# Attention steps on one core: maxima on both sides of the value products, turns by transposes, shared clearings, jobs in other slots

## The edit

- In a double slot the order on TensorE becomes: both score pairs of the first slot, its maxima, all value products, the maxima of the second slot, its score pairs.
- Input, context and middle rows are kept so that two row groups lie side by side, 128 wide. A turn is nine transposes instead of eighteen products with the identity. The input is loaded by two transfers in pieces of 64 elements.
- The banks of a pair (operands, hidden values), and the three of a turn, are cleared by ScalarE and VectorE between them.
- The scale 1/4 moves from the queries into the exponential.
- Jobs take other slots. GpSimd takes the low part of the queries ahead of the first norm.

```diff
-MAX_TURNED_AT = {6: 0, 30: 1, 54: 2}
+MAX_TURNED_AT = {8: 0, 30: 1, 54: 2}
-CTX_TURNED_AT, MID_TURNED_AT = 4, 14
-PROJ_AT = {6: 0, 8: 1}
+CTX_TURNED_AT, MID_TURNED_AT = 6, 20
+PROJ_AT = {10: 0, 12: 1}
-HIDDEN_AT = {18: 0, 22: 1, 26: 2, 28: 3, 32: 4, 34: 5}
+HIDDEN_AT = {22: 0, 24: 1, 26: 2, 28: 3, 32: 4, 34: 5}
-MLP_OUT_AT = {40: 0, 44: 1, 46: 2, 50: 3, 52: 4, 58: 5}
-X_TURNED_AT, C_TURNED_AT = 10, 56
-QUERY_AT = {12: 0, 16: 1}
-KEY_AT = {20: 0, 24: 1}
+MLP_OUT_AT = {40: 0, 42: 1, 46: 2, 48: 3, 52: 4, 58: 5}
+X_TURNED_AT, C_TURNED_AT = 0, 56
+QUERY_AT = {2: 0, 4: 1}
+KEY_AT = {14: 0, 16: 1}
-Q_SPLIT_AT, K_SPLIT_AT, C_SPLIT_AT = 17, 25, 58
+Q_SPLIT_AT, K_SPLIT_AT, C_SPLIT_AT = 5, 17, 58
...
             def load_input(n):
-                sp.dma_start(x_in[:], state_d[slot_of_input(n)].rearrange("(p t) d -> p t d", t=T)).then_inc(x_loaded, 16)
+                rows = state_d[slot_of_input(n)].rearrange("(p l t) (c d) -> l p (t c) d", l=2, t=T // 2, d=LANE)
+                for half in range(2):
+                    sp.dma_start(x_in.rearrange("p t c f -> p (t c) f")[:, :, half * LANE:(half + 1) * LANE], rows[half]
+                                 ).then_inc(x_loaded, 16)
...
                 for c in range(DC):
                     bank = take(name, n, c)
-                    for t in range(3):
-                        for half in range(2):
-                            last = mm(job_ps[half * LANE:(half + 1) * LANE, bank, t * P:(t + 1) * P],
-                                      src[:, half * 3 + t, c * LANE:(c + 1) * LANE], ident[0:P, 0:P])
+                    for t in range(T // 2):
+                        last = nc.tensor.transpose(job_ps[:, bank, t * P:(t + 1) * P], src[:, t, c, :], ident[0:P, 0:P])
                     done.add(last)
...
                 if at == X_TURNED_AT:
-                    pe.wait_ge(x_loaded, 16 * (n + 1))
+                    pe.wait_ge(x_loaded, 32 * (n + 1))
                     turn_features("x", n, x_in)
...
                 for first in range(0, STEP_TILES, 2):
-                    for at in (first, first + 1):
-                        scores(n, at, 0)
-                        maxima(n, at)
-                        scores(n, at, 1)
-                        if at == first and n * STEP_TILES + at:
-                            values(*divmod(n * STEP_TILES + at - 2, STEP_TILES))
-                            values(*divmod(n * STEP_TILES + at - 1, STEP_TILES))
+                    scores(n, first, 0)
+                    scores(n, first, 1)
+                    maxima(n, first)
+                    if n or first:
+                        values(*divmod(n * STEP_TILES + first - 2, STEP_TILES))
+                        values(*divmod(n * STEP_TILES + first - 1, STEP_TILES))
+                    maxima(n, first + 1)
+                    scores(n, first + 1, 0)
+                    scores(n, first + 1, 1)
...
         def _(act):
...
+            def take_operand(name, n, m, bias):
+
+                bank = full(act, name, n, 2 * m + 1)
+                nc.scalar.activation(opT_view[:, m, HALF:S], job_ps[0:DM, bank, 0:HALF], ACT.Identity,
+                                     bias=bias[:, m:m + 1]).then_inc(bank_free[bank], 1)
...
-            def take_hidden(n, i):
-                m, half = divmod(i, 2)
-                bank = full(act, "hid", n, i)
-                nc.scalar.activation(hid[:, m, half * HALF:(half + 1) * HALF], job_ps[:, bank, 0:HALF], ACT.Identity,
+            def take_hidden(n, m):
+                bank = full(act, "hid", n, 2 * m + 1)
+                nc.scalar.activation(hid[:, m, HALF:S], job_ps[:, bank, 0:HALF], ACT.Identity,
                                      bias=bi_col[:, m:m + 1]).then_inc(bank_free[bank], 1)
...
+            def take_hidden(n, m):
+                bank = full(dve, "hid", n, 2 * m)
+                nc.vector.tensor_scalar(hid[:, m, 0:HALF], job_ps[:, bank, 0:HALF], bi_col[:, m:m + 1], None, ALU.add
+                                        ).then_inc(bank_free[bank], 1)
...
+                if n + 1 < STEPS:
+                    split_low(3 * n + 4)
                 if n:
-                    norm_rows(stats1, normed1, n - 1)
+                    norm_rows(stats1, normed1, n - 1, middle_rows)
                     middle_residual(n - 1)
                 if n + 1 < STEPS:
-                    split_low(3 * n + 4)
                     split_low(3 * n + 5)
```

More of the change, by code:

```diff
@@ L330 @@
 MAX_JOINED_AT = {4: 0, 28: 1, 52: 2}
-MAX_TURNED_AT = {6: 0, 30: 1, 54: 2}
-CTX_TURNED_AT, MID_TURNED_AT = 4, 14
-PROJ_AT = {6: 0, 8: 1}
+MAX_TURNED_AT = {8: 0, 30: 1, 54: 2}
+CTX_TURNED_AT, MID_TURNED_AT = 6, 20
+PROJ_AT = {10: 0, 12: 1}
 PROJ_TILES = ((0, 1), (2,))
-HIDDEN_AT = {18: 0, 22: 1, 26: 2, 28: 3, 32: 4, 34: 5}
+HIDDEN_AT = {22: 0, 24: 1, 26: 2, 28: 3, 32: 4, 34: 5}
 GELU_AT = KINDS_SLOTS + 1
-MLP_OUT_AT = {40: 0, 44: 1, 46: 2, 50: 3, 52: 4, 58: 5}
-X_TURNED_AT, C_TURNED_AT = 10, 56
-QUERY_AT = {12: 0, 16: 1}
-KEY_AT = {20: 0, 24: 1}
+MLP_OUT_AT = {40: 0, 42: 1, 46: 2, 48: 3, 52: 4, 58: 5}
+X_TURNED_AT, C_TURNED_AT = 0, 56
+QUERY_AT = {2: 0, 4: 1}
+KEY_AT = {14: 0, 16: 1}
 CV_AT = {GELU_AT: range(T // 2)}
-Q_SPLIT_AT, K_SPLIT_AT, C_SPLIT_AT = 17, 25, 58
+Q_SPLIT_AT, K_SPLIT_AT, C_SPLIT_AT = 5, 17, 58
 SQUARES_AT = 43
-MOMENTS1_AT, NORM1_AT, MOMENTS2_AT, NORM2_AT = 9, 11, 60, 64
-V_PLACED_AT = {2: 2, 50: 0, 62: 1}
 def max_slot(at):
@@ L430, in layers @@
         featT = sb("featT", [2 * LANE, DC, HALF])
-        ctxt = sb("ctx", [P, T, D])
+        ctxt, mid = (sb(n, [P, T // 2, DC, 2 * LANE]) for n in ("ctx", "mid"))
         partial = sb("partial", [P, 3, GH * DH])
         hid = sb("hid", [128, FM, S])
-        x_in = c_tok = sb("c_tok", [P, T, D])
+        c_tok = sb("c_tok", [P, T, D])
         v_next = sb("v_next", [P, T, D])
@@ L465, in layers @@
         job_ps = ctx.enter_context(nc.psum_tensor("la_job", [128, BANKS, 512], F32))
+        x_in = c_tok[:, :, :].rearrange("p t d -> p (t d)").rearrange("p (t c f) -> p t c f", c=DC, f=2 * LANE)
         opT_view = opT[0:DM, :].rearrange("p (m s) -> p m s", m=MT)
@@ L831, in tail_jobs @@
                     pe.wait_ge(normed1, T * (n + 1))
-                    turn_features("mid", n, x1)
+                    turn_features("mid", n, mid)
                 if at in HIDDEN_AT:
@@ L894, in copy_turned @@
             def copy_turned(name, n, dst, scale=1.0, bias=0.0):
-                for c in range(DC):
+                for c in range(0, DC, 2):
                     bank = full(act, name, n, c)
@@ L927, in tail, with projection @@
                 if at in HIDDEN_AT:
-                    for half in range(2):
-                        take_hidden(n, 2 * HIDDEN_AT[at] + half)
-            copy_turned("x", 0, xT)
+                    take_hidden(n, HIDDEN_AT[at])
+            def projection(n, at):
+                if at == X_TURNED_AT:
+                    copy_turned("x", n, xT)
+                if at in QUERY_AT:
+                    if QUERY_AT[at] == 0 and n:
+                        act.wait_ge(low_ready, 3 * n)
+                    take_operand("q", n, QUERY_AT[at], bq_col)
+                if at in KEY_AT:
+                    if KEY_AT[at] == 0:
+                        act.wait_ge(low_ready, 3 * n + 1)
+                    take_operand("k", n, KEY_AT[at], bk_col)
+            for at in range(STEP_TILES):
+                projection(0, at)
             for n in range(STEPS):
@@ L944, in _ @@
                                                  score_ps[0:P, 2 * pair:2 * pair + 2, 0:HALF], ACT.Exp,
-                                                 scale=-1.0 if at < KINDS_SLOTS else 1.0).then_inc(exp_done, 1)
+                                                 scale=-1.0 if at < KINDS_SLOTS else DH ** -0.5).then_inc(exp_done, 1)
                         if at == first and at % T == 0 and tile:
@@ L950, in _ @@
                             tail(n - 1, at)
-                        if n + 1 < STEPS and at == X_TURNED_AT:
-                            copy_turned("x", n + 1, xT)
+                        if n + 1 < STEPS:
+                            projection(n + 1, at)
             copy_out(STEPS * STEP_SPANS - 1)
@@ L980, in sum_squares, with copy_turned, take_operand @@
                                         ALU.add).then_inc(summed, 1)
[L982 to L987, removed]
+            def copy_turned(name, n, dst):
+                bank = full(dve, name, n, 1)
+                if name == "mid":
+                    nc.vector.tensor_scalar(dst[:, 1, :], job_ps[:, bank, 0:HALF], g1_col[:, 1:2], b1_col[:, 1:2],
+                                            ALU.mult, ALU.add).then_inc(bank_free[bank], 1)
+                else:
+                    nc.vector.tensor_copy(dst[:, 1, :], job_ps[:, bank, 0:HALF]).then_inc(bank_free[bank], 1)
+            def take_operand(name, n, m, bias):
+                bank = full(dve, name, n, 2 * m)
```

(62 more changed lines are left out.)

## The computation

```python
S, D, Dh, scale = 717, 192, 16, 1/4
q, k, v, c = heads(x @ Wq + bq), heads(x @ Wk + bk), heads(x @ Wv + bv), heads(x @ Wc + bc)
s1 = 1 - (c @ c.T) / (|c| |c|.T) + eye        # cosine kind
s2 = (q @ k.T) * scale                        # dot kind
p = 0.5 * softmax(s1) + 0.5 * softmax(s2)
ctx = p @ v
mid = layer_norm(ctx @ Wo + bo + x, g1, b1)
x = layer_norm(gelu(mid @ Wi + bi) @ Wo2 + bo2 + mid, g2, b2)
```

## Baseline

| | |
|---|---|
| time, median of 3 runs (lowest to highest) | 6831.54 us (6814.12 to 6834.12) |
| profiled execution: time, span | 6835.73 us, 6834.0 us |
| TensorE busy | 5770.4 us (84%) |
| ScalarE busy | 3993.5 us (58%) |
| VectorE busy | 3830.5 us (56%) |
| GpSimd busy | 2048.0 us (30%) |
| mean granted TensorE clock | 0.964 of full speed |

### Profiler output for the unedited kernel

The page is one execution under the profiler, slowest core; times in us unless marked ns, Lnnn a source line. Parts: engine busy times, 40 slices in busy tenths (PEclk is TensorE's granted clock), DMA queues, the critical chain, the costliest instruction groups (busy, mean ns, idle before and its releaser), DMA issues. The chain is left out here.

```text
span 6834.0 us, 122563 instructions
## 1 busy us (share of the span) xinstructions
PE 5770.4 (84%) x47453; PEld 3276.5 (48%) x47453; DVE 3830.5 (56%) x9094; ACT 3993.5 (58%) x5800; POOL 2048.0 (30%) x1574
## 2 busy tenths in 40 slices
PE   0488988888888888888888888888888888888699
PEld 0244455445545445444545444554445454444465
DVE  7565555555555555555555555555555555554244
ACT  0166666666666666666656666666666666666110
POOL 3222333323333233232333323323333332232200
PEclk9899999999999999999999999999999999999776
DMA  3533222333343322232343332223243333321101
GB/s 116 124 66 70 50 54 57 67 74 70 70 78 63 70 50 55 55 78 63 70 82 66 63 70 57 53 61 66 63 85 70 63 65 68 69 48 26 31 29 32
DMA packets 211808, 438.48 MB, mean 64 GB/s; under 512 B 56125, under 2 KB 80645, under 8 KB 211125
## 3 DMA queue, kind: packets, MB, share of 16 engines
q1 hardware_dynamic: 208181, 424.61, 29.9%
q0 software_dynamic: 3072, 6.30, 0.3%
HBM read 289.49 MB, written 139.02 MB: 63 GB/s over the span
## 5 line engine op out<-in xcount | busy, mean ns | idle before, releaser
L943 ACT ACTIVATE la_prob<-la_score 120x720 f32<-120x720 f32 x4608 | 3290.1, 773 | 1621.9 <-PE la_score L676 1618.0
L1052 DVE TENSOR_REDUCE la_neg_max<-la_job 120x1 f32<-120x360 f32 (+1 forms) x4608 | 2234.8, 523 | 1830.0 <-PE la_job L676 1817.1
L676 PE MATMUL la_out<-la_prob,la_v_aug 120*32 120x360 f32 (+1 forms) x18432 | 1642.3, 474 | 0.6 <-ACT la_prob L943 0.6
L676 PE MATMUL la_job<-la_k_stack,la_q_stack 48*120 48x360 f32 x4608 | 1008.1, 343 | 177.1 <-ACT la_hid L906 59.8
L676 PE MATMUL la_score<-la_c_stack,la_d_stack 48*120 48x360 f32 x4608 | 1052.6, 411 | 50.7 <-ACT la_prob L943 38.5
L676 PE MATMUL la_score<-la_q_stack,la_k_stack 50*120 50x360 f32 x4608 | 939.7, 393 | 118.4 <-ACT la_prob L943 101.3
L1217 POOL TENSOR_TENSOR la_part<-la_opT,la_part 96x1440 fp32r<-96x1440 f32 x96 | 312.1, 3251 | 1636.5 <-DVE la_part L995 1636.5
L676 PEld LDWEIGHTS la_out<-la_prob,la_v_aug 120*32 120x32 f32 (+1 forms) x18432 | 482.8, 109 | 653.0 <-issue 523.7
L676 PEld LDWEIGHTS la_score<-la_q_stack,la_k_stack 50*120 50x120 f32 x4608 | 431.2, 178 | 654.6 <-ACT la_prob L943 581.7
L676 PEld LDWEIGHTS la_job<-la_k_stack,la_q_stack 48*120 48x120 f32 x4608 | 555.8, 181 | 373.5 <-ACT la_hid L906 116.4
L676 PEld LDWEIGHTS la_score<-la_c_stack,la_d_stack 48*120 48x120 f32 x4608 | 475.5, 180 | 496.7 <-ACT la_prob L943 434.2
(11 more groups left out here) (164 smaller groups left out, 5390.9 us busy)
## 6 DMA issues: line engine op xcount, KB each, us to landing
parts_scratch<-la_part SPq DMA_DIRECT2D x192, 540.0 KB, 4.9
la_q_stack<-parts_scratch SPq DMA_DIRECT2D x576, 90.0 KB, 3.3
la_k_stack<-parts_scratch SPq DMA_DIRECT2D x576, 90.0 KB, 4.0
la_c_stack<-parts_scratch SPq DMA_DIRECT2D x576, 90.0 KB, 4.5
la_d_stack<-parts_scratch SPq DMA_DIRECT2D x576, 90.0 KB, 5.0
la_c_tok<-state_scratch SPq DMA_DIRECT2D x32, 540.0 KB, 9.2
la_resid<-state_scratch SPq DMA_DIRECT2D x32, 540.0 KB, 10.6
state_scratch<-la_x SPq DMA_DIRECT2D x32, 540.0 KB, 11.6
```

The source lines that it names most:

```text
L676: return nc.tensor.matmul(out, a, b, start=start, stop=stop)
L943: nc.scalar.activation(prob[:, at % 3, 2 * pair:2 * pair + 2, :], score_ps[0:P, 2 * pair:2 * pair + 2, 0:HALF], ACT.Exp, scale=-1.0 if at ...
L1052: nc.vector.tensor_reduce(neg_max[:, g, half, col:col + 1], keys, AX.XY, ALU.max, negate=True).then_inc(bank_free[bank], 1)
```

## Forecast, written ahead of the run

TensorE was taken to set the pace in the 32 attention steps of about 188 us. A 14 us stall minus a 12 us gain, 2 us more per step, 31 times, about 60 us, gave 6890 us, range 6700 to 7030 us.

## On the chip

New time over old: 1.0385, so slower.

The changed kernel takes 7090.78 us (median of 4 runs, 7078.35 to 7095.06) against 6827.24 us before (median of 4 runs in this comparison): the ratio is 1.0385, with a 95% interval of 1.0364 to 1.0407. It is 3.9% slower; the profiled execution took 7095.06 us. For the runs further down the kernel before was measured again beside them, 6834.47 us (median of 7 runs), and their ratios are to that.

What follows compares the result with a forecast made beforehand.

Steps and rivals of the forecast that it cites:

- The stop: Slot 0 of attention steps: TensorE stands still some 14 us in each of 31 steps, waiting for the late input load.
- The gain: Attention steps: shorter TensorE waits and cheaper input turns save about 12 us a step.
- 8 of the 9.7 us of waits for maxima, hidden values and operands: TensorE in each attention step: new order and two engines clearing each bank pair remove an estimated 8 us.
- Waits for exponentials: Slots left without jobs: TensorE also waits for exponentials; given no size and kept outside the sum.
- The turns: Three turns a step: nine transposes take about 1.3 us instead of 2.07 us each, saving 2.3 us a step.
- The smaller waits: Attention steps: waits for context and projection may give 2 us a step.
- the sign: Whole kernel: slower expected but uncertain, gain and stall being of one size; chances 0.34 faster, 0.14 the same, 0.52 slower.

## Looking back

### Why the direction was right and the time too low

The main cause of the slowdown is the new slot of the input's turn. Its load is issued behind the stack loads on SyncE, after TensorE has come to slot 0, and TensorE stands still for 11.8 us in each of 31 steps. With the same load issued before those loads and everything else of the change kept, the ratio to before went from 1.0385 to 0.9794, a difference of 404 us or 13.0 us a step. With the turn's slot alone moved to 0 in the kernel before, it lost 396 us.

- **The stop was forecast at some 14 us a step; removing it gave back 13.0 us.** The mechanism was right: a load issued 5.5 us after slot 0's jobs were due, and 9.2 us of landing. The wait itself, 11.8 us, is shorter than forecast by 2 us, mostly because the double slots without long jobs ahead of slot 0 had become slower and TensorE came later: from the start of the cosine turn to slot 0's jobs it was 31.6 us before and 33.4 us after. The forecast left out the clock: behind the stop it stood at 0.50, and the input's turn and the value products took 2.06 and 2.63 us there, 1.34 and 1.42 us at full clock, 1.9 us more between them. Against this stands 0.6 us a step by which waits for operands grew once the stop was gone (35.1 to 53.9 us in all). The Trainium skill, "TensorE: Matmul & The Clock Gate", section "Loop structure matters more than you think", says that a long wait for DMA in the loop leaves the products after it at half rate. The trace agrees, 0.50 behind the 11.89 us stop and 1.00 at the same place when the load comes early.

- **The gain was forecast at about 12 us a step and was 4.6 us. This is the step that failed.** It shows free of the stop in the run with the early load: 2.1% or 141 us under before, in 31 steps. The forecast had 8 of the 9.7 us of waits for maxima, hidden values and operands going, by the new order around the value products and by two engines on each pair of banks. In that run they fell from 313.1 to 268.7 us in all, 1.4 us a step. The two means did not work alike, as four kernels show, with and without the new order, with and without the other parts (waits of the profiled execution, median times):

| | order before | new order |
|---|---|---|
| all else as before: these waits, time | 313.1 us, 6834.47 us | 194.2 us, 6757.62 us |
| all else as changed, load early: these waits, time | 367.6 us, 6702.50 us | 268.7 us, 6691.49 us |

  The new order alone took 119 us off these waits, 3.8 us a step, about half of the 8. All the other parts together put 54.5 us (in the old order) to 74.5 us (in the new one) on them. Why the order took no more can be read at a double slot with a job, of before and then of after:

```profile
3011.35 0.33 PE L676 MATMUL la_job<-la_k_stack,la_q_stack 48*120 48x360 f32 x2
...
3012.39 2.05 PE L676 MATMUL la_job<-la_featT,la_wi 64*128 64x360 f32 x11 [0.55 <-DVE la_neg_max L1052]
```

```profile
2946.68 0.42 PE L680 MATMUL la_job<-la_k_stack,la_q_stack 48*120 48x360 f32 x2
...
2947.82 2.05 PE L680 MATMUL la_job<-la_featT,la_wi 64*128 64x360 f32 x11 [0.39 <-DVE la_neg_max L1088]
```

  The job still waits for VectorE to clear a bank of the last maxima: 1.04 us from those maxima to the job before, 1.14 us after. Only the work put between them changed (0.55 us of waiting became 0.39). Moving maxima away from each other did not move the last ones away from the job that needs their banks, and what fell away is about a third of such a wait. The maxima are also waited for more often, 446 times with the early load against 373 before.

  The second engine on a pair could not help with the hidden values. The maxima behind a hidden-value job wait for the first bank of the pair alone. Here is such a place in the kernel before, where ScalarE clears both banks, and then in the changed kernel with the early load and the old order, where VectorE clears the first bank and ScalarE the second:

```profile
3008.61 1.01 ACT L906 ACTIVATE la_hid<-la_job,la_bi_col 128x360 f32<-128x360 f32 x2 [1.93 <-PE la_job L676]
...
3009.22 0.42 PE L676 MATMUL la_job<-la_k_stack,la_q_stack 48*120 48x360 f32 x1 [0.32 <-ACT la_hid L906]
```

```profile
2947.36 0.59 DVE L1019 TENSOR_SCALAR la_hid<-la_job,la_bi_col 128x360 f32<-128x360 f32 x1 [1.79 <-PE la_job L680]
...
2948.00 0.42 PE L680 MATMUL la_job<-la_k_stack,la_q_stack 48*120 48x360 f32 x1 [0.36 <-DVE la_hid L1019]
```

  ScalarE was still at its second bank, until 3009.62, when TensorE went on at 3009.22. VectorE now clears the first one in 0.59 us, ScalarE needed 0.56 us for one; the mean of these waits went from 0.33 to 0.39 us (63.4 and 75.1 us over 191 waits). What the moved slots add to the waits was not measured apart from this.

- **Waits for exponentials were named and left outside the sum. They belonged in it.** They rose by 118 us, 3.8 us a step. The score pairs of a double slot's second slot and of the next one's first slot now stand next to each other, and where no long job is between them TensorE waits for the exponentials of the pairs before. That the rise comes from this order is shown: the order alone raised these waits by 163 us in the kernel before and by 153 us beside the other parts. Two neighbouring double slots without long jobs, by the first score of each, before and then after:

```profile
2917.48 0.42 PE L676 MATMUL la_score<-la_q_stack,la_k_stack 50*120 50x360 f32 x2 [0.52 <-ACT la_prob L943]
...
2921.16 0.42 PE L676 MATMUL la_score<-la_q_stack,la_k_stack 50*120 50x360 f32 x2 [0.57 <-ACT la_prob L943]
```

```profile
3037.77 0.42 PE L680 MATMUL la_score<-la_q_stack,la_k_stack 50*120 50x360 f32 x2 [0.23 <-ACT la_prob L965]
...
3041.77 0.43 PE L680 MATMUL la_score<-la_q_stack,la_k_stack 50*120 50x360 f32 x2 [0.70 <-ACT la_prob L965]
```

  One such double slot took 3.68 us before and takes 4.00 us after, and 0.94 us of it are these waits (0.70 and one of 0.24 within it), where it was 0.57 us.

- **The turns were right**: 2.07 us became 1.34 us at full clock, 2.2 us a step for three turns. **The smaller waits were forecast at 2 us and gave more**: those for the context, the turned maxima, the bias loads and the rows fell by 133.5 us from before to the run with the early load (162.5 to 29.0), 4.3 us a step, which hides part of the miss.

These terms come near the whole: 1.4 + 2.2 + 4.3 - 3.8 = 4.1 us a step, against 4.6 us by the medians. They were picked from the larger waits of one profiled execution, in which 31 steps took 133 us less than before (5833 to 5700 us from the first cosine turn to the last), 4.3 us a step. The 13.0 us of loss and the 4.6 us of gain are both measured from the run with the early load, so by construction they leave the measured slowdown: 8.4 us, times 31 about 260 us. The forecast set 14 against 12 and got 60 us. As a difference of two like terms it carried the whole error of the gain. That the sign came out right is in part luck: it hung on 2 us between two estimates, one of which was wrong by 7 us, and the error happened to fall on the side of the forecast.

Still open is why the new order, worth 77 us on the kernel before, is worth no more than about 11 us beside the other parts. How much the shared clearings, the short turns and the new slots each give was not taken apart.

### What to carry to other kernels

Before a job is moved earlier in an in-order engine's queue, follow what it waits for back to the queue that issues it: here the load stood behind 36 others, and its 9.2 us from issue to use came on top. A wait on a shared bank is priced from its last user to the next one: here parting the other users took about a third off it, and a second engine on the other bank of a hidden-value pair took nothing. When the gain and the loss of a forecast are of one size, work out the doubtful term from the rows of a single slot, before and after, and count the waits that the new order makes as well as those that it removes.

### What the runs showed of the hardware

The input in pieces of 256 bytes came as fast as in whole rows: 8.4 us median for each half of 270 KB after, 9.2 us for the 540 KB before. From issue to the turn it was 9.2 us in a stop of the changed kernel and 9.2 us in one of the kernel with only the slot moved, whose load is whole rows. Issued ahead of the 36 stack loads, each half landed in 4.7 us (median). The Trainium skill, "DMA: Bandwidth & Descriptors", section "Specifications", wants at least 512 bytes in a transfer for the full rate; no loss from it shows in this load.

The clock stood lower behind each of the 31 stops for the input. Over the 5 us behind a stop of 10.3 to 15.3 us it was 0.50 to 0.67 in the changed kernel, 0.53 in the mean (0.50 behind the 11.89 us shown). In the kernel with only the slot moved it was 0.50 to 0.74, 0.58 in the mean; behind 13.56 us of waiting it was 0.65, and the turn took 3.75 us instead of 2.07. A stop in every step is paid a second time in the products behind it.
